# Four routing stages rewritten: norm tiles written once, logits in fours, a threshold search per partition, one-hot columns by three engines

## The diff under test

The norm loop of the routing stages gets functions of its own, without loop instructions. VectorE writes each tile once, into `m.xn`; TensorE turns four tiles ahead and then issues the logits of four tiles, alternating between the four groups of 32 partitions; the ring of turned tiles has 8 places. In the search the weights are turned once, so that each partition holds the weights of one expert for 256 tokens; a candidate is one number per partition, three compares add up their own results, and one product with a 128x128 matrix, which is 1 where two partitions hold the same expert, sums over partitions. The result is turned back at the end. VectorE writes only the compare `in_col`; ScalarE writes two of the three one-hot columns from it, GpSimd the third, and TensorE's products wait for all three.

```diff
-def norm_loop_dve(nc, dve, s, m, b):
-    with dve.Fori(0, NT // RING) as g:
-        for j in range(RING):
-            t = g * RING + j
-            dve.wait_ge(s.transposed, t + 1)
-            for out, sem in ((b.tile[:, j, :], s.normed), (m.xn[:, t, :], s.kept)):
-                nc.vector.tensor_scalar(out, m.x[:, t, :], b.mean[:, bass.ds(t, 1)], b.rstd[:, bass.ds(t, 1)],
-                                        ALU.subtract, ALU.mult).then_inc(sem, 1)
-
-def norm_loop_act(nc, act, s, b, psT, keeps_turned=False, extra=None):
-
+        tile=sb("tile", [P, RING, D]) if ring == XR else None, xT=sb("xT", [P, ring, D]))
...
+def route_norm_dve(nc, dve, s, m, b):
+
+    for t in range(NT):
+        nc.vector.tensor_scalar(m.xn[:, t, :], m.x[:, t, :], b.mean[:, t:t + 1], b.rstd[:, t:t + 1],
+                                ALU.subtract, ALU.mult).then_inc(s.normed, 1)
...
+def route_norm_act(nc, act, s, b, psT, xT, psR, turned):
...
+    def logits_out(four):
+        act.wait_ge(s.projected, four + 1)
+        nc.scalar.copy(turned[:, four, :], psR[:, four % 2, 0:P]).then_inc(s.read, 1)
+
+    for four in range(NT // 4):
+        for j in range(4):
+            t = 4 * four + j
+            act.wait_ge(s.transposed, t + 1)
+            if four >= 2:
+                act.wait_ge(s.projected, four - 1)
+            nc.scalar.copy(xT[:, t % RING, :], psT[:, t % XR, 0:D]).then_inc(s.xT_ready, 1)
+        if four:
+            logits_out(four - 1)
+    logits_out(NT // 4 - 1)
+
+
+def route_norm_pe(nc, pe, s, m, psT, xT, psR, wr):
+
+    def transposes(t):
+        pe.wait_ge(s.normed, t + 1)
+        if t >= XR:
+            pe.wait_ge(s.xT_ready, t - XR + 1)
+        for k in range(KC):
+            last = nc.tensor.transpose(psT[:, t % XR, k * P:(k + 1) * P], m.xn[:, t, k * P:(k + 1) * P], m.ident[:])
+        last.then_inc(s.transposed, 1)
+
+    def logits(four):
+        pe.wait_ge(s.xT_ready, 4 * four + 4)
+        if four >= 2:
+            pe.wait_ge(s.read, four - 1)
+        for k in range(KC):
+            for j in range(4):
+                last = nc.tensor.matmul(psR[32 * j:32 * j + 32, four % 2, 0:P], wr[:, k, :],
+                                        xT[:, (4 * four + j) % RING, k * P:(k + 1) * P],
+                                        start=(k == 0), stop=(k == KC - 1), skip_group_check=True)
+        last.then_inc(s.projected, 1)
+
+    for t in range(4):
+        transposes(t)
+    for four in range(NT // 4):
+        for t in range(4 * four + 4, min(4 * four + 8, NT)):
+            transposes(t)
+        logits(four)
+
...
+                for c in range(0, KT, FETCH):
+                    nc.gpsimd.tensor_tensor(col_hot[:, c:c + FETCH, 2, :], in_col[:, c:c + FETCH, :],
+                                            bc(tile_of[:, c:c + FETCH].unsqueeze(2), [P, FETCH, NS]), ALU.mult)\
+                        .then_inc(s.tile_hot, 1)
...
-                norm_loop_act(nc, act, s, b, psT, extra=logits_out)
+                route_norm_act(nc, act, s, b, psT, b.xT, psR, turned)
                 act.wait_ge(s.to_exp, 1)
                 nc.scalar.activation(ex[:], ex[:], ACT.Exp).then_inc(s.exped, 1)
+                act.wait_ge(s.table_made, 3)
+                act.wait_ge(s.cols_made, 1)
+                for k in range(K):
+                    tiles = slice(k * NT, (k + 1) * NT)
+                    nc.scalar.activation(col_hot[:, tiles, 0, :], in_col[:, tiles, :], ACT.Copy, scale=float(k + 1))\
+                        .then_inc(s.lane_hot, 1)
+                nc.scalar.activation(col_hot[:, :, 1, :], in_col[:], ACT.Copy, scale=lane[:]).then_inc(s.lane_hot, 1)
...
                 if top2:
+                    pe.wait_ge(s.wt_made, 1)
+                    rows = wt[:].rearrange("p t e -> p (t e)")
+                    for h in range(2):
+                        last = nc.tensor.transpose(psW[:, h * P:(h + 1) * P], rows[:, h * P:(h + 1) * P], m.ident[:])
+                    last.then_inc(s.wt_turned, 1)
                     with pe.Fori(0, ROUNDS // 3) as turn3:
                         for i in range(3):
-                            pe.wait_ge(s.asked_bit, turn3 * 3 + (i + 1))
-                            for k in range(3):
-                                last = nc.tensor.matmul(psB[:, k, :], m.ones[:], above[:, k], start=True, stop=True)
-                            last.then_inc(s.counted_bit, 1)
-                    pe.wait_ge(s.asked_bit, ROUNDS + 1)
+                            pe.wait_ge(s.asked_bit, turn3 * 9 + (3 * i + 3))
+                            nc.tensor.matmul(psB, same_expert[:], counts_of[:], start=True, stop=True)\
+                                .then_inc(s.counted_bit, 1)
+                    pe.wait_ge(s.row_made, 1)
+                    nc.tensor.transpose(psE, found_at[:], m.ident[0:E, 0:E]).then_inc(s.row_turned, 1)
+                    pe.wait_ge(s.asked_bit, 3 * ROUNDS + 1)
                     nc.tensor.matmul(psS, m.ones[:], count_in[:], start=True, stop=True).then_inc(s.counted_bit, 1)
...
                 for c in range(KT):
                     if c % FETCH == 0:
                         pe.wait_ge(s.hot, c // FETCH + 1)
+                        pe.wait_ge(s.tile_hot, c // FETCH + 1)
+                        pe.wait_ge(s.lane_hot, K + 1)
                     last = nc.tensor.matmul(psF, part_hot[:, c, :], col_hot[:, c], start=(c == 0),
                                             stop=(c == KT - 1))
                 last.then_inc(s.hot, 1)
...
+                if top2:
+                    dve.wait_ge(s.apart_made, 1)
+                    link(nc.vector.tensor_scalar(apart[:], apart[:], E - 1, None, ALU.bitwise_and))
+                    link(nc.vector.tensor_scalar(same_expert[:], apart[:], 0.0, None, ALU.is_equal))
...
+                    nc.vector.nop().then_inc(s.wt_made, 1)
                     link(nc.vector.memset(cur[:], 0.0))
                     for k in range(4):
                         link(nc.vector.memset(m.bits[:, k, :], float(k << 28)))
-                    four = [P, 4, E]
-                    each = [P, 3, NT, E]
+                    bits = m.bits[:].rearrange("p k o -> p (k o)")
+                    dve.wait_ge(s.wt_turned, 1)
+                    link(nc.vector.tensor_copy(wt_rows[:], psW))
                     with dve.Fori(0, ROUNDS // 3) as turn3:
                         for i in range(3):
                             step = turn3 * (3 * turn) + i * turn
-                            nc.vector.tensor_tensor(cand[:].bitcast(U32), bc(cur[:].bitcast(U32), four),
-                                                    bc(m.bits[:], four), ALU.bitwise_or).then_inc(s.bit_step, 1)
+                            nc.vector.tensor_tensor(cand[:].bitcast(U32), bc(cur[:].bitcast(U32), [P, 4]), bits,
+                                                    ALU.bitwise_or).then_inc(s.bit_step, 1)
                             dve.wait_ge(s.bit_step, step + 1)
-                            nc.vector.tensor_tensor(above[:], bc(wt[:].unsqueeze(1), each), bc(cand[:, 1:4, :].unsqueeze(2), each),
-                                                    ALU.is_ge).then_inc(s.asked_bit, 1)
+                            for k in range(3):
+                                nc.vector.tensor_scalar(above[:, k, :], wt_rows[:], cand[:, k + 1:k + 2], 0.0, ALU.is_ge, ALU.add,
+                                                        accum_out=counts_of[:, k:k + 1]).then_inc(s.asked_bit, 1)
                             nc.vector.tensor_scalar(m.bits[:], m.bits[:], 2, None, ALU.logical_shift_right)\
                                 .then_inc(s.bit_step, 1)
                             dve.wait_ge(s.counted_bit, turn3 * 3 + (i + 1))
-                            nc.vector.tensor_reduce(counts_of[:], psB.rearrange("p k (t e) -> p k e t", e=E), AX.X,
-                                                    ALU.add).then_inc(s.bit_step, 1)
+                            dve.wait_ge(s.bit_step, step + 2)
+                            nc.vector.scalar_tensor_tensor(out=cand[:, 1:4], in0=psB, scalar=float(cap),
+                                                           in1=cand[:, 1:4], op0=ALU.is_ge, op1=ALU.mult)\
+                                .then_inc(s.bit_step, 1)
                             dve.wait_ge(s.bit_step, step + 3)
-                            nc.vector.scalar_tensor_tensor(out=cand[:, 1:4, :], in0=counts_of[:], scalar=float(cap),
-                                                           in1=cand[:, 1:4, :], op0=ALU.is_ge, op1=ALU.mult)\
-                                .then_inc(s.bit_step, 1)
+                            nc.vector.tensor_reduce(cur[:], cand[:], AX.X, ALU.max).then_inc(s.bit_step, 1)
                             dve.wait_ge(s.bit_step, step + 4)
-                            nc.vector.tensor_reduce(cur[:, 0, :], cand[:].rearrange("p k e -> p e k"), AX.X, ALU.max)\
-                                .then_inc(s.bit_step, 1)
```

(98 more changed lines are left out.)

## The computation

```python
x = x + 0.5 * switch(_layernorm(x), ...)
x = x + favor(_layernorm(x), ...)
x = x + 0.5 * switch(_layernorm(x), ...)
x = x + 0.5 * top2(_layernorm(x), ...)
x = x + causal(_layernorm(x), ...)
x = x + 0.5 * top2(_layernorm(x), ...)
...
# switch
probs = jax.nn.softmax(x @ w_switch + b_switch, axis=-1)
routes = probs.argmax(axis=-1)
pos = (jnp.cumsum(oh, axis=0) * oh).sum(-1) - 1
keep = pos < capacity
...
# top2
topw, topi = jax.lax.top_k(jax.nn.softmax(xf @ router_w.T, axis=-1), 2)
topw = topw / (topw.sum(-1, keepdims=True) + 1e-06)
order = jnp.lexsort((-fw, fe))
rank = jnp.arange(N * K) - starts[se]
keep = rank < capacity
```

## Baseline

| what | |
|---|---|
| time, median of 3 runs | 3999.22 us (3997.93 to 4008.24) |
| the profiled execution: its own time, its span | 3996.7 us, 3994.9 us |
| busy over the span | TensorE 81%, VectorE 67%, ScalarE 50%, GpSimd 11% |
| routing stage of the first top-two layer | from about 1033 to 1186 us of the span |
| its norm loop, to the first copy of logits | 1047.46 to 1080.31 us |
| its search, 15 rounds | 1092.84 to 1148.30 us |
| its one-hot columns and rows, to the copy of what was found | 1164.98 to 1182.40 us |
| granted clock of TensorE there | 0.81 from 1046 to 1064 us, 1.00 from 1064 to 1081 us, 0.50 from 1092 to 1184 us |

### Its profile

The page is one execution under the profiler, slowest core; times in us unless marked ns, Lnnn a source line. Parts: engine busy times, 40 slices in busy tenths (PEclk is TensorE's granted clock), DMA queues, the critical chain, the costliest instruction groups (busy, mean ns, idle before and its releaser), DMA issues. The chain is left out here.

```text
span 3994.9 us, 80720 instructions
## 1 busy us (share of the span) xinstructions
PE 3254.8 (81%) x29466; PEld 2103.1 (53%) x29466; DVE 2681.8 (67%) x4349; ACT 2010.2 (50%) x4173; POOL 427.1 (11%) x508
## 2 busy tenths in 40 slices
PE   3958799639429995769999999999999999529994
PEld 2932588529219995423444444444444444319994
DVE  5656245667665555578878888888888772665554
ACT  2726244218104442206777777677777768204441
POOL 1310011303002210300000000000000000012210
PEclk7979799869759998868989999999999999759997
DMA  7414777234213222240001000100000000113223
GB/s 234 154 58 130 83 80 83 24 133 170 87 41 110 102 93 98 110 136 2 18 10 26 18 18 11 26 18 18 13 20 10 6 6 2 43 47 116 96 88 138
DMA packets 221704, 267.05 MB, mean 67 GB/s; under 512 B 19456, under 2 KB 181120, under 8 KB 221184
## 3 DMA queue, kind: packets, MB, share of 16 engines
q1 hardware_dynamic: 210688, 234.01, 22.2%
q0 software_dynamic: 10752, 29.37, 2.1%
HBM read 184.40 MB, written 78.91 MB: 66 GB/s over the span
## 5 line engine op out<-in xcount | busy, mean ns | idle before, releaser
L1791 DVE TENSOR_REDUCE attn_pmax<-attn_psS 128x2 f32<-128x1024 f32 (+3 forms) x1152 | 1289.0, 1135 | 223.1 <-PE attn_psS L1685 133.5
L1769 ACT ACTIVATE attn_prob<-attn_psS 128x512 f32<-128x512 f32 (+3 forms) x2304 | 1167.1, 562 | 497.4 <-PE attn_psS L1704 373.1
L1729 PE MATMUL attn_psO<-attn_prob,causal_values 128*17 128x256 f32 (+2 forms) x8464 | 684.1, 396 | 15.0 <-ACT attn_oT L1775 15.0
L1679 PE MATMUL attn_psS<-causal_K,causal_Q 50*128 50x512 f32 (+3 forms) x2304 | 587.0, 504 | 61.1 <-DVE attn_pmax L1791 47.0
L1704 PE MATMUL attn_psS<-causal_Q,causal_K 50*128 50x512 f32 (+3 forms) x2304 | 511.4, 435 | 19.5 <-ACT attn_prob L1769 17.4
L1679 PEld LDWEIGHTS attn_psS<-causal_K,causal_Q 50*128 50x128 f32 x2304 | 232.6, 194 | 521.9 <-issue 336.7
L1704 PEld LDWEIGHTS attn_psS<-causal_Q,causal_K 50*128 50x128 f32 x2304 | 244.9, 191 | 107.4 <-ACT attn_prob L1769 58.9
L1729 PEld LDWEIGHTS attn_psO<-attn_prob,causal_values 128*17 128x17 f32 x8464 | 142.1, 96 | 258.1 <-issue 128.3
L1645 POOL MEMSET causal_Q<- 2x1024 f32 x64 | 60.5, 945 | 1509.2 <-PE attn_psS L1710 1464.2
L2186 DVE TENSOR_TENSOR favor_a<-favor_psA,favor_mask 128x512 f32<-128x512 f32 x128 | 82.5, 686 | 140.7 <-PE favor_psA L2006 140.6
L637 PE MATMUL top_b_x_psG<-top_b_x_aTp,top_b_x_w1p 128*128 128x320 f32 x768 | 135.0, 312 | 3.0 <-DVE top_b_x_w1p L840 3.0
(11 more groups left out here) (624 smaller groups left out, 5063.1 us busy)
## 6 DMA issues: line engine op xcount, KB each, us to landing
x_normed<-in_L_ffn_w SPq DMA_DIRECT2D x32, 1024.0 KB, 6.4
qk_pairs<-causal_split_parts SPq DMA_DIRECT2D x32, 512.0 KB, 2.7
tokens<-x_normed SPq DMA_DIRECT2D x12, 1024.0 KB, 4.5
x_normed<-expert_outs SPq DMA_DIRECT2D x12, 1024.0 KB, 10.4
qk_parts<-favor_split_parts SPq DMA_DIRECT2D x32, 384.0 KB, 2.7
favor_qs<-qk_parts SPq DMA_DIRECT2D x96, 128.0 KB
favor_ks<-qk_parts SPq DMA_DIRECT2D x96, 128.0 KB
causal_Q<-qk_pairs SPq DMA_DIRECT2D x192, 64.0 KB, 2.3
```

What stands on the lines that cost most here:

```text
L1679: mm = nc.tensor.matmul(psS[:, banks[b], 0:w], Q[n % QR][stack, p, qt * P:(qt + 1) * P], K[stack, ring, p, 0:w], start=True, stop=c < i, s ...
L1729: mm = nc.tensor.matmul(psO[32 * h:32 * h + DH + 1, q0:q1], V[:, kt, g * G + h, :], prob[:, prob_unit(n, kt) % PR, h, q0:q1], start=first, ...
L1769: nc.scalar.activation(prob[:, k % PR, 2 * p + b, q0:QB], psS[:, banks_of[ev][b], q0:QB], ACT.Exp, scale=DH ** -0.5).then_inc(s.st_done, 1)
L1791: nc.vector.tensor_reduce(pmax[:, n % 2, qt * G + 2 * p:qt * G + 2 * p + 2, c], psS[:, banks_of[ev][0]:banks_of[ev][0] + 2, 0:w], AX.X, AL ...
```

## Forecast, written ahead of the run

In the four routing stages, what ends a step was taken to set the end, with TensorE limiting the norm loop. Norm loops 36, search 34 and one-hot columns 6 us sum to 76 us: 3923 us, range 3896 to 3952 us.

## On the chip

Run time went down by 2.7%.

The changed kernel took 3895.38 us (median of 4 runs, 3876.07 to 3909.81) against 4003.73 us of the kernel before on the same chips: ratio 0.9726, 95% interval 0.968 to 0.9772.

The account below looks back on a forecast made before the run.

Parts of the forecast that it names:

- the norm loops: Norm loops of the four routing stages: logits of four tiles issued side by side save 9 us per stage, 36 us.
- the search: Search rounds: 1.25 us less each, 19 us over 15, less 2 us for turning; 17 us, twice: 34 us.
- the one-hot columns: 4.30 us of VectorE's work moves to ScalarE and GpSimd; 2 us gained twice, 1 us in two other stages: 6 us.
- ScalarE's copies and a slow clock at the start: Norm loops: these eat some of the 13 us per stage, so 9 us is taken.
- the whole bound: Norm loops: with full overlap four tiles' logits cost one 0.55 us, 1.65 us less per four, 13 us per stage.
- The transposes: Norm loops: TensorE's transposes take 0.37 us of a tile's 0.92 us; no saving counted.
- Writing tiles once gives nothing by itself: Norm loops: TensorE is the limit and VectorE, writing every tile twice, still waits 8.76 us, so one write gains nothing.
- TensorE would start late: One-hot columns: TensorE waits for ScalarE before its first product, then has 64 left, so 2 us of 4.30 us counts.
- The stores of the first stage: First routing stage: stores that finish late could cost some microseconds of the gain.
- The strongest way to end slower: Interleaved logits hinder each other, 32 us more; accumulating passes of about 1 us take the search's gain: about 4015 us.

## Afterwards

### Why the kernel became faster than predicted

The direction was right and the size of the largest term was wrong: 108 us measured (91 to 128 us by the interval), 76 us forecast. That the time fell outside the stated range, by less than 1 us, and not just inside it is chance, as runs of one kernel spread by 34 us. In the traces the norm loops gave 67.1 us where 36 were forecast, the search 36.8 where 34 were, the one-hot columns 1.0 where 6 were, and the stretch from there to the experts' weights cost 6.3 us where the sum had nothing. So the last two hid a part of the miss in the first.

**The main cause is the new order of TensorE's work in the four norm loops, with each tile written once: 67 us.** The stretch from the statistics to the first logits fell from about 36 us to 18.6 to 19.9 us per stage in the traces, 67.1 us together. With the old norm loop alone put back into the changed kernel the stretches were back at 35.7 to 36.2 us, and it took 3961.14 us, 66 us more. The prediction gave this term 36 us.

**The step that was mis-sized.** The forecast let the logits of four tiles (a four) overlap, at most 13 us per stage, took off 4 us of that for ScalarE's copies and a slow clock at the start, and counted nothing for the transposes. Measured were 15.7 to 17.4 us, beyond the bound. Step by step:

- The logits gave the whole bound. A four took 0.58 us instead of 4 x 0.55 = 2.20 us, 1.62 us less, 13.0 us per stage with eight fours. Most of it is overlap: with all four tiles in one group of 32 partitions the same sixteen products took 1.87 us, so the four groups are worth 1.29 us per four, 10.3 us per stage. The Trainium skill, page "TensorEngine Tiling (Array Packing)", section Key Properties, says that different tiles of the array can load weights and multiply in parallel; the two runs agree. The other 0.33 us per four come with taking the products in a row.
- The transposes were counted as fixed at 0.37 us per tile. Those of four tiles in a row need 1.02 us instead of 1.48 us, which is 3.7 us per stage that the forecast put at nothing. From tile by tile (0.92 us per tile, 3.68 us per four) to four tiles in a row in one group (1.87 + 1.02 = 2.89 us) it is 0.79 us per four, 6.3 us per stage, for logits and transposes. With the overlap that makes 16.6 us, what the stages show. TensorE then changes between turning and multiplying once per four instead of four times, and its weight loads stand still for 0.17 to 0.20 us at each such change in both kernels; that this change is what costs the time is the reading that fits, and no run shows it apart from the order.
- ScalarE ate nothing: 1.20 us of copies and 0.27 us for the logits fit into the 1.60 us of a four. The slow clock ate nothing of the difference either. In the first top-two stage, after 43 us without work for TensorE, the granted clock was 0.50 (the level of 1.2 GHz) for the first 3.6 us of the changed loop and 0.99 (nearly all at 2.4 GHz) behind that; before the change it was 0.50 for 4.5 us and 0.96 in the 12 us behind that. So both kernels paid for it.

**"Writing tiles once gives nothing by itself" was right only for the old order.** With one write and logits tile by tile the norm loops took 34.6 to 35.9 us, 0.1 to 1.2 us less than before. But with logits in fours and the second write put back they took 25.9 to 26.0 us instead of 18.6 to 19.9: two writes of 0.32 us are 0.65 us per tile, against 0.40 us of TensorE. The prediction did not follow the limit to the engine that would come next. Of the 67 us, some 27 need the single write as well.

**The search was right.** Finding the weight at which 640 tokens are above it was to give 17 us per top-two stage, 34 us; the stretch with the search fell by 18.7 and 18.1 us. A round went from 3.70 to 2.35 us on average: three accumulating compares 0.40 us apart replaced two passes of 0.96 us, and the wait for TensorE fell from 0.83 to 0.30 us.

**The one-hot columns gave 1 us of the 6 that were counted.** The forecast feared that TensorE would start late, as it waits for ScalarE. It did start late, but had caught up before the last columns came. What took the gain was GpSimd, which now writes the third column. VectorE's passes over the one-hot rows, all but the first of the eight, grew from 1.22 to 1.74 us while GpSimd multiplied beside them, 3.7 us in a top-two stage, against 4.3 us taken off VectorE; and GpSimd's own eight products took 13.19 us and ended last. In the first top-two stage each of TensorE's last four groups of eight products started 0.1 us after the end of one of them, the last group 0.7 us behind VectorE's last pass. With the same column written by VectorE and GpSimd idle the passes were back at 1.22 us and the stretch 1.4 to 1.9 us shorter than in the changed kernel. How long GpSimd's products would take with VectorE idle was not run, so how much is due to the slower passes and how much to GpSimd's own length stays open. The Trainium skill, page "SBUF — State Buffer", section "Who interferes with whom", says that a VectorE instruction with two inputs in SBUF contends with a GpSimd instruction that reads SBUF; this trace agrees, with 1.74 against 1.22 us.

**The stores of the first stage** were named as a risk of some microseconds, and it came: the weights of the experts start 8.4 us after the places are found instead of 3.9 us, since the store of zeros is queued behind the tiles and ends last: SyncE waits for it until 5.6 us behind that point. Where the norm loop of this stage stayed at 30 us or more (the old loop, logits tile by tile, or one group) it was 4.4 us. That leaves 11.5 us of 16 in this stage. The other 1.8 us of the 6.3 lie in the three other stages, and their cause stays open.

The strongest way to end slower, that interleaved logits hinder each other, was wrong: with the products of each tile issued one after the other instead, a four's logits took 0.60 us instead of 0.58. Nor does its 4015 us come out of its own terms: 32 us more in the norm loops, nothing from the search and 6 us off for the columns make 4025 us of 3999.

### What to carry to other kernels

Where TensorE alternates between small products and transposes, do several of each in a row, and let the products of neighbouring tiles land in different groups of 32 partitions: here that, with one write per tile, took a tile from 0.92 to 0.40 us. After speeding up the engine that sets the pace, cost the next one at the new pace: a second write that was free at 0.92 us per tile costs 6 to 7 us per stage at 0.40. Work moved to GpSimd can come back on VectorE where VectorE's passes beside it read two operands from SBUF: here 3.7 of 4.3 us did, and GpSimd ended last. Time the neighbours and the moved work.

### What the runs showed of the hardware that was not expected

- Sixteen fp32 products of 128x32 weights by 128 columns need 0.58 us over four groups of 32 partitions and 1.87 us in one, 3.2 times; alternating between the groups is not needed for it (0.60 us group by group).
- GpSimd and VectorE go in step: GpSimd's eight products of 320 elements start 1.66 us apart from the second on, and so do VectorE's passes beside them, which last 1.74 instead of 1.22 us. What a GpSimd product would take alone was not run.
- A compare of 256 elements that adds up its result follows the one before by 0.40 us, its read of the sum included, where a plain pass over 256 elements, the write of a normed tile, follows by 0.32 us.
